# Third stage of a four-stage kernel: GpSimd's pair sums written per head, its rows of ones set later

### What is the reference?

```python
def _L1_xattn_ref(memory, query, seq_mask, b):
    Q = _split_heads(query, H) * depth ** (-0.5)
    k_mem, v_mem = jnp.split(memory, 2, axis=2)
    K = _split_heads(k_mem, H)
    V = _split_heads(v_mem, H)
    logits = jnp.einsum('bhqd,bhkd->bhqk', Q, K) + b[0]
    mask = seq_mask.astype(jnp.float32)[:, None, None, :]
    logits = logits + -1e+30 * (1.0 - mask)
    weights = jax.nn.softmax(logits, axis=-1)
    out = jnp.einsum('bhqk,bhkd->bhqd', weights, V)
    ...
x = x + _L0_xattn_ref(_layernorm(x, axis=-1), ctx_2048, ...)
x = x + _L0_ffn_ref(_layernorm(x, axis=-1), ...)
x = x + _L1_xattn_ref(ctx_2048, _layernorm(x, axis=-1), mask_BxS2_ik0, L1_xattn_b)
x = x + _L1_ffn_ref(_layernorm(x, axis=-1), ...)
```

### What was edited?

GpSimd's pair sum of 128 x 2048 becomes four of 128 x 512, one for each head, with one semaphore increment behind the fourth. The ones that it writes into `kT` go from three memsets of 2 x 4096, one ahead of the first root and two behind it, to twelve of 2 x 1024, all behind the first norm (`xn_done`).

```diff
                 wait(pool, sums_done, G * PAIRS + j - 1)
-                nc.gpsimd.tensor_tensor(ps[j % 2][:, :, :], pT[(c - 1) % RING][:, :, :], pT[c % RING][:, :, :], ALU.add
-                                        ).then_inc(ps_done, 1)
+                for e in range(GH):
+                    ins = nc.gpsimd.tensor_tensor(ps[j % 2][:, e, :], pT[(c - 1) % RING][:, e, :], pT[c % RING][:, e, :],
+                                                  ALU.add)
+                ins.then_inc(ps_done, 1)
 
             pool.wait_ge(const_done, 7)
-            nc.gpsimd.memset(kT[0][SPLIT:DEEP, :, :].bitcast(F32), 1.0).then_inc(ones_done, 1)
-            pool.wait_ge(ones_done, 1)
             root(0)
-            pool.wait_ge(rstd_done, 1)
-            for i in (1, 2):
-                nc.gpsimd.memset(kT[i][SPLIT:DEEP, :, :].bitcast(F32), 1.0).then_inc(ones_done, 1)
+            pool.wait_ge(xn_done, 1)
+            for i in range(3):
+                for e in range(GH):
+                    ins = nc.gpsimd.memset(kT[i][SPLIT:DEEP, e, :].bitcast(F32), 1.0)
+                ins.then_inc(ones_done, 1)
             pool.wait_ge(ones_done, 3)
             root(1)
```

### What does the profiler show before the change?

How to read it: one execution, slowest core, us unless ns; L and a number is a source line. 1 busy time by engine, 2 the same in 40 slices (tenths; PEclk the granted TensorE clock), 3 DMA queues, 4 the chain that set the end, 5 groups by cost and what they waited for, 6 DMA issues and landing times. The chain is left out here.

```text
span 4021.7 us, 62869 instructions
## 1 busy us (share of the span) xinstructions
PE 3540.1 (88%) x21858; PEld 2578.9 (64%) x21874; DVE 2639.2 (66%) x4956; ACT 1794.5 (45%) x2730; POOL 1254.6 (31%) x878
## 2 busy tenths in 40 slices
PE   7999999999999999999999999998454898889688
PEld 6777777777777777777777777776232344334377
DVE  5765767566566756657666665674787777787444
ACT  3444445344444534444443444443343455555322
POOL 3322322323242232323223232321001244444422
PEclk9999999999999999999999999999697799999899
DMA  2000001000100100100010010000212534442111
GB/s 77 23 29 30 18 29 35 15 23 29 35 18 29 35 15 23 38 26 18 29 35 24 14 43 25 14 24 4 71 58 77 133 101 125 108 118 74 44 43 32
DMA packets 200163, 174.80 MB, mean 43 GB/s; under 512 B 21600, under 2 KB 177632, under 8 KB 199904
## 3 DMA queue, kind: packets, MB, share of 16 engines
q1 hardware_dynamic: 199328, 170.64, 14.8%
q10 hardware_dynamic: 576, 0.79, 0.1%
HBM read 116.86 MB, written 16.78 MB: 33 GB/s over the span
## 5 line engine op out<-in xcount | busy, mean ns | idle before, releaser
L716 DVE CUSTOM_DVE_ANT_0 a_scored<-a_slot,a_zero 128x1024 f32<-128x1024 f32 x512 | 626.4, 1223 | 672.9 <-PE a_slot L486 653.2
L637 ACT ACTIVATE a_probs<-a_scored,a_bias 128x1024 f32<-128x1024 f32 x512 | 591.2, 1155 | 488.3 <-DVE a_bias L720 487.7
L497 PE MATMUL a_tb<-a_ident,a_probs 128*128 128x128 f32 x4096 | 559.4, 279 | 88.8 <-DVE a_pt L726 76.7
L497 PEld LDWEIGHTS a_tb<-a_ident,a_probs 128*128 128x128 f32 x4096 | 488.7, 144 | 181.6 <-DVE a_pt L726 88.0
L513 PE MATMUL a_pv<-a_pt,a_v 128*64 128x256 f32 x4096 | 531.2, 397 | 2.7 <-issue 2.7
L340 POOL TENSOR_SCALAR a_kst<-a_k_raw 128x1024 fp32r<-128x1024 f32 x128 | 132.3, 1051 | 1243.4 <-ACT a_k_raw L619 1243.4
L1699 ACT ACTIVATE c_pT<-c_slot,c_pen_key 128x1024 f32<-128x1024 f32 x256 | 284.8, 1114 | 255.5 <-PE c_slot L1610 254.7
L1514 POOL TENSOR_TENSOR c_ps<-c_pT 128x2048 f32<-128x2048 f32 x64 | 294.1, 4596 | 334.5 <-ACT c_pT L1699 265.5
L643 ACT COPY a_pt<-a_tb 128x512 f32<-128x512 f32 x512 | 298.4, 583 | 221.2 <-PE a_tb L497 219.7
L1803 DVE CUSTOM_DVE_ANT_0 c_plain<-c_slot,c_penalty 128x1024 f32<-128x1024 f32 x256 | 305.8, 1221 | 120.8 <-PE c_slot L1565 100.3
L513 PEld LDWEIGHTS a_pv<-a_pt,a_v 128*64 128x64 f32 x4096 | 274.5, 140 | 162.5 <-issue 66.6
(11 more groups left out here) (234 smaller groups left out, 6854.2 us busy)
## 6 DMA issues: line engine op xcount, KB each, us to landing
a_ctx_in<-in_ctx SPq DMA_DIRECT2D x32, 512.0 KB, 4.6
a_wk_raw<-in_L_xattn_Wkv SPq DMA_DIRECT2D x64, 256.0 KB, 2.8
a_wv_raw<-in_L_xattn_Wkv SPq DMA_DIRECT2D x32, 512.0 KB, 3.9
c_kT<-c_kh SPq DMA_DIRECT2D x128, 128.0 KB, 2.4
a_wq_raw<-in_L_xattn_Wq SPq DMA_DIRECT2D x64, 128.0 KB, 2.5
c_k_in<-in_ctx SPq DMA_DIRECT2D x16, 512.0 KB, 4.2
c_kT<-c_kl SPq DMA_DIRECT2D x64, 128.0 KB, 2.4
c_v<-in_ctx SPq DMA_DIRECT2D x16, 512.0 KB, 3.9
```

The source lines that it names most:

```text
L497: mm = nc.tensor.transpose(tb[k][:, j * P:(j + 1) * P], p[s % 2][:, m:m + P], ident[:, :])
L637: nc.scalar.activation(p[s % 2][:, :], scored[s % 2][:, :], ACT.Exp, bias=bias[:, s:s + 1], scale=SCALE, accum_out=dsum[:, s:s + 1]).then_ ...
L716: nc.vector.tensor_tensor_reduce(scored[s % 2][:, :], src[:, :], zero[:, 0:1].to_broadcast([P, M]), 1.0, LEAST, ALU.add, ALU.max, rowmax[: ...
```

### How long did it take before?

| | before |
|---|---|
| time, median of 3 runs | 4016.7 us (4004.76 to 4023.65) |
| the profiled execution: its time, its span | 4023.55 us, 4021.7 us |
| PE, PEld busy over the span | 3540.1 us (88%), 2578.9 us (64%) |
| DVE, ACT, POOL busy over the span | 2639.2 us (66%), 1794.5 us (45%), 1254.6 us (31%) |
| third stage, 3320 to 3400 us: PE, DVE, ACT, POOL busy | 71.81, 62.82, 45.89, 39.32 us of 80 |
| granted TensorE clock in that stretch | 0.98 |
| pair sum L1514 on GpSimd | 64 times, mean 4596 ns |
| pair sum, GpSimd idle before it | 334.5 us, most of it for ScalarE's exponent |

### Did it help?

New time over old: 0.9857, so faster.

The changed kernel takes 3958.26 us (median of four runs, 3941.1 to 3962.2) against 4020.18 us (four runs, 4004.76 to 4026.14). The ratio is 0.9857, with a 95% interval of 0.983 to 0.9884: some 57 us faster, with an interval of 47 to 68. (The two medians differ by 61.9 us, which lies inside that interval.)

The account below looks back on a forecast made before the run. TensorE was taken to bound the third stage, busy 71.81 of 80 us and held back by a slot that VectorE frees late. A gain of 27 + 6 - 1 = 32 us gave 3986 us, range 3970 to 4006.

Parts of the forecast that it names:

- A lockout lasts as long as the GpSimd instruction that runs, and VectorE gets a turn between two of them: Third stage: tiny VectorE operations wait for the running GpSimd instruction; sums per head cut this to at most about 1.15 us.
- The head: Start of the third stage: four norm operations beside two memsets take 7.92 us and would lose 6 us, on the path.
- A longer tail: Last group of the third stage: the added fixed cost of the split sums costs perhaps 1 us.
- The lockouts of the steady stretch: Third stage: TensorE's waits behind penalty, late outputs and maxima, 35.5 us; four fifths given back, about 27 us.
- The slot ring takes up a wait of 1 us: Third stage: the slot ring absorbs a wait of 1 us, the reason given for counting four fifths of 35.5 us.
- The rival: Third stage: no VectorE turn between sums, some 21 lockouts grow about 0.6 us each, about 4024 us; chance of slower 0.04.

### Why the prediction missed its range

The main cause of the measured outcome: a VectorE operation that needs what GpSimd holds waits until the running GpSimd instruction ends, and the pair sums now run as four instructions of 1.28 us instead of one of 4.59 us. With the sums split and nothing else changed, the stage's steady stretch (from its first exponent on ScalarE to its last) fell from 610.6 to 563.1 us, 47.5 of the 48.0 us that it lost in the full change. TensorE then waited some 34 us less, and its matmuls were busy for 13 us less, since its clock, which had fallen to half after the longest waits, stayed up.

The forecast was 3986 us (3970 to 4006), where the terms of its sum, 27 + 6 - 1 us, give 3985; measured were 3958 us.

- **A lockout lasts as long as the GpSimd instruction that runs, and VectorE gets a turn between two of them: right.** VectorE's small operation on the key penalty, 0.23 us alone, took 4.53 us with whole sums, 2.35 us with each sum in two instructions (halves) and 1.25 us with four (quarters). The Trainium skill says in "SBUF — State Buffer", section "Who interferes with whom", that VectorE in its two-port modes and GpSimd share one pair of ports, which the first to issue holds for its whole instruction while the other fully blocks; these three numbers agree. It says there too that a VectorE instruction with at most one input in SBUF, outside the two-port modes, does not contend; the row maximum, whose other input is in PSUM, took 1.22 us at the median before and after, and 1.23 us at most, beside sums of either length.
- **The head (from GpSimd's first instruction of the stage to the first exponent), 6 us: right.** It fell from 61.5 to 55.0 us, as the norm's four operations took 1.38 us instead of 7.92 us. With the sums alone split, the head stayed at 61.5 us.
- **A longer tail (behind the last exponent), 1 us: near in size, cause not shown.** It grew by 1.5 us, from 14.0 to 15.5 us. But it grew by 0.5 us with the split sums alone, and by 0.8 us where only the penalty's operation was moved and every sum stayed whole.
- **The lockouts of the steady stretch, 27 us: mis-sized; measured 48 us.** This is the step that failed. The sum counted only TensorE's waits behind the penalty, the outputs and the split maxima, four fifths of 35.5 us (which are 28.4 us, not 27). These three did fall by about that, from 35.5 to 7.9 us, but this was in part luck: the first two, 29.6 us, went whole, and the third grew by 2.0 us. Some smaller waits fell by 7 us more: 34.9 us of idle time in all. The greater part that was missing is the clock, a term that the sum did not have. After each of the seven waits of 2.3 us behind the locked penalty, TensorE's granted clock fell to 0.5 for some 3.4 us. The same matmuls were busy for 13.0 us longer before than after. Half of 3.4 us, seven times, makes 12 us, an estimate; an eighth fall and a start of the stretch that stood at half clock 3 us longer belong to the same 13.0 us, so the seven have somewhat less than all of it. The falls could have been read in the trace of before: eight matmuls of the values take 1.93 us behind such a wait and 1.07 us elsewhere. Moving the penalty's operation out of the sums' way, with the sums whole, took 29.8 us off the stretch, where the seven waits alone came to 16.2 us, and all eight falls of the clock were gone.
- **"The slot ring takes up a wait of 1 us" (the three score tiles between TensorE and the other engines): too little, about 2 us.** Lockouts add 4.3 us to the penalty's operation, and TensorE waited 2.3 us. They add 2.1 us with halves, and it waited for nothing. They add 2.9 us to the two operations that split the maxima (3.29 less 0.35 us), and TensorE waited 1.0 us per output; with quarters they add 1.9 us, and it waited for no output. So the loss is what goes beyond about 2 us, and it is not in proportion: halves of the sums left the outputs' 13.4 us nearly whole at 12.5 us.
- **The rival, a slower kernel at 4024 us because back-to-back sums leave VectorE no turn: did not come.** VectorE gets its turn between back-to-back sums, and the fixed cost is small: four quarters last 5.15 us instead of 4.59 us, while GpSimd has time to spare: with quarters it is busy for 322 of the stretch's 562 us.

The sum as measured is 48.0 + 6.5 - 1.5 = 53.0 us in the stage. The times differ by some 57 us (47 to 68), and parts of the kernel that were not changed vary by 13 us between profiled runs, so nothing is left over that asks for another cause. Some things stay open. In the first group the clock fell an eighth time before, 24 us into the stretch, just behind a wait of 1.5 us; the same wait stands in the kernel with the penalty's operation moved, and no fall followed it there. The seven long waits recur every 78.5 us, and each fall comes 0.9 to 1.0 us after its wait, so they are one case seen seven times in one profiled run, and not seven independent ones; whether every run of the kernel before has these falls is not shown. The ones' new place was not run alone; what it brings is read from the head of the full change beside that of the split sums alone.

### What carries over to other kernels?

When a tiny operation of VectorE takes as long as a GpSimd instruction beside it, cut the GpSimd instruction or move the tiny operation to where GpSimd is idle; here the GpSimd work that is off the critical path grew by 0.56 us a sum, and TensorE never waited for one in the steady stretch. Ask what the buffers between the engines take up: here only a lockout beyond some 2 us cost TensorE anything. So cut until the lockout is under it, and count two dependent small operations as two lockouts. Where TensorE idles for some microseconds, look at the granted clock and the length of its matmuls just after the wait, for the price may be well above what the list of waits says: here some 28 us (an estimate, 16.2 us and 12 us of clock) instead of 16.2 us.

### What did the runs show of the hardware?

- In the kernel before, each of seven TensorE idle times of 2.3 us, 78.5 us apart, was followed by half the clock, about 1 us after work had begun again and for some 3.4 us. An idle time of 1.5 us was followed by a fall in this kernel and by none in the kernel with the penalty's operation moved, whose fourteen waits for the outputs, of up to 1.0 us, were followed by none either.
- Cutting an instruction in two does not halve the delay of two dependent operations beside it: 3.29 us beside whole sums, 3.24 us beside halves, 2.27 us beside quarters.
